# Two depthwise convolutions on one Trainium2 core: border rows through DRAM, or from tile to tile

## The chip, the cores and the metric

The program runs on one core of one Trainium2 chip. The metric is device time in microseconds of one execution; lower is better. A core has TensorE (PE, matrix products into PSUM), VectorE (DVE), ScalarE (ACT), GpSimd (POOL) and SyncE (SP), each with an instruction stream of its own, worked off in order and joined to the others by semaphores. DMAs are issued here from SyncE's stream, a few from ScalarE's; 16 DMA engines move the data. The issue of a DMA is an instruction too: in the trace it stands under "SPq" or "ACTq", with a duration of its own, and an engine's next instruction comes after it.

## The reference

The input x has 4 images of 96 channels of 128 x 128 values in fp32. Group norm is taken over 32 groups of 3 channels of an image. Cut to what is computed:

```
def _gn(v, G=32, eps=1e-05): ...            # (g - mean) / sqrt(var + eps) over 3 channels x 128 x 128

def _L0_conv_ref(x, w1, w3, w5, alpha):     # depthwise 1x1, 3x3 and 5x5, mixed with the input
    return alpha[0] * x + alpha[1] * out1 + alpha[2] * out3 + alpha[3] * out5

def _L1_conv_ref(x, w, b):                  # one 3x3 kernel for every channel, and a bias
    ...
x = x + _L0_conv_ref(_gn(x), ...)
x = x + _L1_conv_ref(_gn(x), ...)
return x
```

The first step, called X here, is one depthwise 5x5 convolution of the normalized input, with kernels that the program puts together itself. The second, Y, is a 3x3 convolution of the normalized sum.

## The kernel before

**Units.** The 32 groups are worked off in 16 units of two groups. In a unit each group holds half of the 128 partitions (64 each), and each half is laid out as image rows: a partition p of a half holds image row p (half image e = 0) and row p + 64 (e = 1) of 3 channels and 4 images. So a tile of a unit is 128 partitions x 4 images x 3 channels x 2 half images x 128 values.

**Convolution as products.** For a channel, a banded matrix (64 x 64) of weights along the image's rows is multiplied with the tile shifted by t columns, once for each of the 5 (X) or 3 (Y) horizontal taps t. The normalized values are kept as a high part in fp16 and a low part that is what the rounding left over; the weights too have two parts. A band times 64 rows of one half image leaves out what crosses from row 63 to row 64. Those rows come from the other half image, by a halo tile: for X 2 rows at each of 2 sides, for Y 1 row at each. `halo[X]` holds, for each half of the partitions, 60 rows: 3 parts (high, low, and high once more for the weights' low part) x 4 border rows x 5 taps. `halo[Y]` holds 18: 3 x 2 x 3. A row of 1580 fp16 elements (4 images x 3 channels x 132 columns, less 4) is stored once for each tap, moved by that many elements. One product with 60 (or 35) rows of halo weights then adds all that is missing to a channel's half image (`edge`, lines 423 to 432).

**Border rows before.** `edges_out` (lines 203 to 225) waits until high and low part of a unit are written (semaphores hi_done, lo_done) and stores the border rows to a scratch array in DRAM, in 8 DMAs for X (lines 216 and 217) and 4 for Y (lines 221 and 224). `edges_in` (lines 227 to 240) waits until they have landed, and until the products of the unit two before are done with the halo buffer (conv_done), and then reads from DRAM with overlapping rows, one element further for each tap: line 238, two DMAs for each unit. The semaphore halo_in tells TensorE.

**Order.** Nothing is scheduled by a program; the order on each engine is written out by hand. The loop has 18 periods (PERIODS). In period j TensorE does X of unit j and then Y of unit j - 2; ScalarE normalizes unit j + 1 for X and j - 1 for Y; GpSimd subtracts the rounded high part (low part, line 868) and adds a part of the results (line 877); VectorE takes products out of PSUM into the unit's own tile (line 698) and takes statistics (line 642). SyncE's stream in a period (lines 347 to 363): border rows of Y j - 2 out, three bands of unit j + 1, every second period two windows of bands to DRAM, border rows of Y in; two batches of stores or loads; border rows of X j + 1 out; another batch; border rows of X in; another batch. Loads come in odd periods, stores in even ones. Line 304 loads bands, line 285 stores windows, lines 251 and 264 load and store pairs of units. The last unit's Y borders are issued by ScalarE (lines 608 and 609). `halo_landed` (line 195) gives the count that halo_in has to reach, and the weights that fit the halo's rows are picked by GpSimd at the start (lines 882 to 894).

Of the kernel before, what the change touches and what calls it, by code (L numbers as in the profile page):

```python
# [5 lines left out]
def preact_conv_stack(nc: bass.Bass, x: bass.AP, w1: bass.AP, w3: bass.AP, w5: bass.AP, alpha: bass.AP,  # L6
# [19 lines left out]
    K5 = 5  # L26
# [27 lines left out]
    with ctx:  # L54
# [7 lines left out]
        edge_dram = [nc.dram_tensor(f"edge_scratch{s}", [2, 2, 3, 2, FAR[s], ROW], fp16, kind="Internal").ap() for s in (X, Y)]  # L62
# [74 lines left out]
        edges_landed = [sem(f"edges_landed{s}") for s in "XY"]  # L137
# [57 lines left out]
        def halo_landed(n):  # L195

            return 32 * (n // 2 + 1)
# [5 lines left out]
        def edges_out(eng, s, i):  # L203

            p = i % 2
            pitch = gn[s][0:1, 0, 0, 0, 0, 0, :].ap[0][0]
            eng.wait_ge(lo_done[s], NB * (i + 1))
            if split(s, i):
                eng.wait_ge(lo_split_done[s], 2)
            eng.wait_ge(hi_done[s], NB * (i + 1))  # L210
            for side in range(2):
                if s == X:
                    for g in range(2):
                        row = R * g + (0, R - 2)[side]
                        src = gn[s][row:row + 2, p, :, 1 - side, :, :, :].rearrange("r h b c w -> r h (b c w)")
                        eng.dma_start(edge_dram[s][p, g, 0:2, side, :, :].rearrange("h r e -> r h e"), src).then_inc(edges_landed[s], 16)
                        eng.dma_start(edge_dram[s][p, g, 2, side, :, :], src[:, 0, :]).then_inc(edges_landed[s], 16)
                else:
                    row = (0, R - 1)[side]
                    src = gn[s][row:row + 1, p, :, 1 - side, :, :, :]  # L220
                    eng.dma_start(edge_dram[s][p, :, 0:2, side, 0, :],
                                  bass.AP(src.tensor, src.offset, [[R * pitch, 2], [2 * ROW, 2], [1, ROW]]))\
                       .then_inc(edges_landed[s], 16)
                    eng.dma_start(edge_dram[s][p, :, 2, side, 0, :],
                                  bass.AP(src.tensor, src.offset, [[R * pitch, 2], [1, ROW]])).then_inc(edges_landed[s], 16)

        def edges_in(eng, s, i):

            p = i % 2
            taps = TAPS[s]  # L230
            rows = 2 * FAR[s]
            n = 3 * rows * len(taps)
# [722 lines left out]
```

## Time and profile before

| | |
|---|---|
| median of 2 runs | 418.74 us (414.94 and 422.53) |
| the profiled execution | 414.68 us; its span 412.9 us |
| busy share of the span | PE 77%, DVE 77%, ACT 74%, POOL 64% |
| matrix products | 5206 |
| instructions | 12579 |
| granted TensorE clock, mean | 0.921 |
| moved by DMA | 70.01 MB, 170 GB/s in the mean; HBM read 41.10 MB, written 28.09 MB |
| DMA issues for border rows | 128 (X out), 32 (X in), 64 (Y out), 32 (Y in), of which 6 by ScalarE |

How to read it: busy time counts the work of an engine and not the issue of DMAs, so SyncE has no share in this table, and its own rows have to be asked for. The chain that ended last goes by shares of the span 46% over DVE, 18% over PE, 11% over SyncE's issues, 10% over DMAs and 5% over ACT. A time given for an issue is what the issuing stream was occupied by it; the data land later.

### The profile page before, as it was taken

To read this page: it belongs to the slowest core of one execution; us is meant where nothing else is said; L and a number is where in the kernel's file an instruction comes from. 1 tells how busy PE (TensorE), PEld (TensorE's weight loads), DVE (VectorE), ACT (ScalarE), POOL (GpSimd) and SP (SyncE) were. 2 spreads that over 40 slices of the span, in tenths; PEclk is the share of its full clock that TensorE was granted. 3 is DMA by queue.
4 is the path that set the end of the run, shared out by engine and by line. 5 is a ranking of instruction groups with operands and counts; after the bars stand their busy time and mean duration, and the time that the engine had idled before them with its cause. 6 is when DMAs were issued, how large, how long until landed. Compare 5 with 4: busy or idle time off the path is not lost.

```text
span 412.9 us, 12579 instructions
## 1 busy us (share of the span) xinstructions
PE 317.1 (77%) x5206; PEld 277.2 (67%) x5206; DVE 318.3 (77%) x688; ACT 304.0 (74%) x372; POOL 262.2 (64%) x206
## 2 busy tenths in 40 slices
PE   2495849727979797979797879879698879897540
PEld 2363647616969797967696769877677669896320
DVE  7776989854778989877889596969798777699520
ACT  1317734199969999979798896999798979967320
POOL 6414525077867888868778585878686868855511
PEclk9997797995989999989898998999999999999685
DMA  7579495201887669667986789767977526701955
GB/s 156 157 194 250 126 238 127 74 6 50 205 213 198 187 175 219 149 186 207 219 198 176 198 207 217 200 184 182 208 183 215 157 77 185 197 23 47 275 164 152
DMA packets 113213, 70.01 MB, mean 170 GB/s; under 512 B 4732, under 2 KB 110084, under 8 KB 113156
## 3 DMA queue, kind: packets, MB, share of 16 engines
q1 hardware_dynamic: 106464, 65.90, 62.5%
q10 hardware_dynamic: 6692, 3.30, 3.1%
q8 instruction: 41, 0.67, 0.7%
q14 instruction: 16, 0.13, 0.1%
HBM read 41.10 MB, written 28.09 MB: 168 GB/s over the span
## 4 chain that ended last, share of the span: by engine, by line
DVE 46%; PE 18%; SPq 11%; DMA 10%; ACT 5%; issue 4%; ACTq 2%; POOL 1%; POOLq 0%; DVEq 0%
DVE xt L698 25%; PE ps L378 17%; DVE stats L642 17%; DMA haloX<-edge_scratch 4%; DMA xt<-in_x_dram 3%; SPq L264 2%; SPq L238 2%; ACT gn_f L552 2%; ACT cross L562 1%; SPq L304 1%; DMA edge_scratch<-gnY 1%; SPq L251 1%; ACTq L245 1%; SPq L245 1%; DMA edge_scratch<-gnX 1%
## 5 line engine op out<-in xcount | busy, mean ns | idle before, releaser
L378 PE MATMUL ps<-gnX,band 64*64 64x512 f16 x2880 | 189.6, 410 | 43.2 <-DVE xt L698 31.5
L378 PEld LDWEIGHTS ps<-gnX,band 64*64 64x64 f16 x2880 | 165.7, 189 | 61.3 <-issue 54.0
L698 DVE SCALAR_TENSOR_TENSOR xt<-ps,unscale,xt 128x512 f32<-128x512 f32 (+1 forms) x194 | 143.6, 748 | 40.6 <-PE ps L378 38.2
L868 POOL TENSOR_TENSOR gnX<-gn_f,gnX 128x768 f16<-128x768 f32 x60 | 92.7, 1545 | 53.1 <-ACT gnX L553 53.1
L552 ACT ACTIVATE gn_f<-xt,g_add,g_mul 128x768 f32<-128x768 f32 x120 | 122.1, 1018 | 4.9 <-DVE g_add L682 4.3
L642 DVE BATCH_NORM_STATS2 stats<-xt 128x6 f32<-128x384 f32 x256 | 121.1, 545 | 5.1 <-DMA xt<-in_x_dram 4.6
L378 PE MATMUL ps<-gnY,band 64*64 64x512 f16 x1728 | 107.2, 387 | 6.8 <-DVE xt L698 6.8
L868 POOL TENSOR_TENSOR gnY<-gn_f,gnY 128x768 f16<-128x768 f32 x60 | 92.7, 1545 | 30.8 <-ACT gnY L553 30.8
L378 PEld LDWEIGHTS ps<-gnY,band 64*64 64x64 f16 x1728 | 94.2, 187 | 15.0 <-issue 8.4
L877 POOL TENSOR_TENSOR xt<-xt,cross 128x512 f32<-128x512 f32 x47 | 61.7, 1314 | 47.4 <-ACT cross L562 47.2
L562 ACT ACTIVATE cross<-ps,unscale 64x512 f32<-64x512 f32 x94 | 64.2, 683 | 21.9 <-PE ps L378 20.2
L553 ACT ACTIVATE gnX<-xt,g_add,g_mul 128x768 f16<-128x768 f32 x64 | 64.6, 1014 | 1.1 <-DVE g_add L682 1.1
L553 ACT ACTIVATE gnY<-xt,g_add,g_mul 128x768 f16<-128x768 f32 x64 | 64.7, 1015 | 0.0
L531 ACT ACTIVATE std<-var,eps_t 128x8 f32<-128x8 f32 x19 | 5.7, 301 | 66.0 <-DVE var L665 65.9
L378 PE MATMUL ps<-haloX,halo_wX 60*64 60x512 f16 x192 | 21.3, 394 | 6.9 <-DMA haloX<-edge_scratch 6.9
L378 PE MATMUL ps<-haloY,halo_wY 35*64 35x512 f16 x192 | 20.1, 393 | 4.0 <-DMA haloY<-edge_scratch 4.0
L440 PEld LDWEIGHTS ps_s<-stats,ones_mean 64*64 64x64 f32 x76 | 6.4, 153 | 19.7 <-issue 10.2
L440 PE MATMUL ps_s<-stats,ones_mean 64*64 64x32 f32 x76 | 6.2, 235 | 17.3 <-DVE stats L642 16.5
L649 DVE TENSOR_REDUCE ps_s<-ps_s 128x8 f32<-128x32 f32 x19 | 3.8, 198 | 16.2 <-PE ps_s L440 16.2
L378 PEld LDWEIGHTS ps<-haloX,halo_wX 60*64 60x64 f16 x192 | 8.2, 108 | 9.4 <-DMA haloX<-edge_scratch 9.0
L378 PEld LDWEIGHTS ps<-haloY,halo_wY 35*64 35x64 f16 x192 | 7.9, 108 | 7.8 <-DMA haloY<-edge_scratch 5.7
L665 DVE TENSOR_REDUCE var<-ps_s 128x8 f32<-128x64 f32 x19 | 4.2, 223 | 9.0 <-PE ps_s L447 9.0
(78 smaller groups left out, 99.4 us busy)
## 6 DMA issues: line engine op xcount, KB each, us to landing
out_dram<-xt SPq DMA_DIRECT2D x56, 384.0 KB, 4.8
xt<-in_x_dram SPq DMA_DIRECT2D x48, 384.0 KB, 5.9
band<-diag_scratch SPq DMA_DIRECT2D x48, 160.0 KB, 2.9
haloX<-edge_scratch SPq DMA_DIRECT2D x32, 185.2 KB
xt<-in_x_dram SPq DMA_DIRECT2D x20, 192.0 KB, 4.1
xt<-in_x_dram ACTq DMA_DIRECT2D x12, 192.0 KB, 4.3
out_dram<-xt SPq DMA_DIRECT2D x12, 192.0 KB, 4.1
haloY<-edge_scratch SPq DMA_DIRECT2D x30, 55.5 KB
```

The costliest lines, as they stand in the source:

```text
L238: eng.dma_start(halo[s][R * g:R * g + n, p, :, :, :].rearrange("r b c w -> r (b c w)")[:, 0:EDGE], bass.AP(src.tensor, src.offset + taps[0 ...
L245: eng.dma_start(xt[HALVES[g], (n // 2) % NX, b, n % 2, :, :, :].rearrange("p c e w -> p (c e) w"), x[b, c:c + CG, :, :].rearrange("c (e p) ...
L264: eng.dma_start(out[b, c:c + 2 * CG, :, :].rearrange("c (e p) w -> p (c e) w", e=2), xt[HALVES[g], m % NX, b, :, :, :, :].rearrange("p u c ...
L378: mm = nc.tensor.matmul(ps[to, c, half, :], weights(rows, half), moving(rows, half), start=first, stop=last)
L440: nc.tensor.matmul(ps_s[rows, 0:8 * NB], ones_mean[rows, :], stats[rows, n % 2, :, :, :, :].rearrange("h s b e (d t) -> h (s b e d) t", d= ...
L552: nc.scalar.activation(gn_f[:, f_slot(s, i, b), :, :, :], src, ACT.Identity, **by)
L553: nc.scalar.activation(gn_hi[s][:, i % 2, :, b, :, PAD:PAD + W].rearrange("p e c w -> p c e w"), src, ACT.Identity, **by).then_inc(hi_done ...
L562: cr = nc.scalar.activation(cross[to, c, :, :].rearrange("p b w -> p (b w)"), ps[frm, c, 1, :], ACT.Identity, scale=unscale[frm, NU * CG:N ...
L642: st = nc.vector.bn_stats(stats[:, q_of(at, i) % 2, at, b, e, :], flat[:, SUB * e:SUB * (e + 1)])
L698: ev = nc.vector.scalar_tensor_tensor(out=here, in0=ps[frm, c, half, :].rearrange("h (b w) -> h b w", b=NB), scalar=unscale[rows, at:at + ...
L868: nc.gpsimd.tensor_tensor(gn_lo[s][:, i % 2, :, b, :, PAD:PAD + W].rearrange("p e c w -> p c e w"), gn_f[:, f_slot(s, i, b), :, :, :], gn_ ...
L877: nc.gpsimd.tensor_tensor(here, here, cross[:, c, :, :], ALU.add).then_inc(cross_added, 1)
```

## The change

`edges_out` and `edges_in` become one function, `edges`. It waits for the same semaphores (hi_done, lo_done, and conv_done for the buffer), and then issues one DMA for each half of the partitions, side, border row and part: the source is one partition's row in the fp16 tile, read 5 (or 3) times with an offset of one element each, the target 5 (or 3) partitions of the halo tile. The scratch array in DRAM and its semaphore are gone. The rows of the halo tile stand in another order (taps outermost, then part, side and row), so that the weights are picked in that order too, and the tile's filling with ones has to be waited for ahead of the first unit's borders. Where both functions were called, one call stands now, at the place of `edges_out`.

```diff
--- before.py
+++ after.py
@@ -59,7 +59,6 @@
             return ctx.enter_context(nc.semaphore(name))
 
         diag_dram = nc.dram_tensor("diag_scratch", [NK, WIN, RUN], fp16, kind="Internal").ap()
-        edge_dram = [nc.dram_tensor(f"edge_scratch{s}", [2, 2, 3, 2, FAR[s], ROW], fp16, kind="Internal").ap() for s in (X, Y)]
         k_w1 = sb("k_w1", [NK, 1])
         k_w3 = sb("k_w3", [NK, 3, 3])
         k_w5 = sb("k_w5", [NK, K5, K5])
@@ -134,7 +133,6 @@
         x_in = [[sem(f"x_in{r}b{b}") for b in range(NB)] for r in range(NX)]
         band_in = [sem(f"band_in{p}") for p in range(2)]
         stored = [sem(f"stored{r}") for r in range(NX)]
-        edges_landed = [sem(f"edges_landed{s}") for s in "XY"]
         halo_in = [[sem(f"halo_in{s}{p}") for p in range(2)] for s in "XY"]
         conv_done = [sem("conv1_done"), sem("conv2_done")]
         evac_done = [sem("evac1_done"), sem("evac2_done")]
@@ -192,52 +190,38 @@
 
             return sum(crossed(n, c) for n in range(i + 1) for c in range(CG))
 
-        def halo_landed(n):
-
-            return 32 * (n // 2 + 1)
+        def halo_landed(s, n):
+
+            return 192 * FAR[s] * (n // 2 + 1)
 
         def split(s, i):
 
             return (s, i) in ((X, 0), (Y, LAST))
 
-        def edges_out(eng, s, i):
+        def edges(eng, s, i):
 
             p = i % 2
-            pitch = gn[s][0:1, 0, 0, 0, 0, 0, :].ap[0][0]
+            taps = TAPS[s]
+            near = 2 * FAR[s]
             eng.wait_ge(lo_done[s], NB * (i + 1))
             if split(s, i):
                 eng.wait_ge(lo_split_done[s], 2)
             eng.wait_ge(hi_done[s], NB * (i + 1))
-            for side in range(2):
-                if s == X:
-                    for g in range(2):
-                        row = R * g + (0, R - 2)[side]
-                        src = gn[s][row:row + 2, p, :, 1 - side, :, :, :].rearrange("r h b c w -> r h (b c w)")
-                        eng.dma_start(edge_dram[s][p, g, 0:2, side, :, :].rearrange("h r e -> r h e"), src).then_inc(edges_landed[s], 16)
-                        eng.dma_start(edge_dram[s][p, g, 2, side, :, :], src[:, 0, :]).then_inc(edges_landed[s], 16)
-                else:
-                    row = (0, R - 1)[side]
-                    src = gn[s][row:row + 1, p, :, 1 - side, :, :, :]
-                    eng.dma_start(edge_dram[s][p, :, 0:2, side, 0, :],
-                                  bass.AP(src.tensor, src.offset, [[R * pitch, 2], [2 * ROW, 2], [1, ROW]]))\
-                       .then_inc(edges_landed[s], 16)
-                    eng.dma_start(edge_dram[s][p, :, 2, side, 0, :],
-                                  bass.AP(src.tensor, src.offset, [[R * pitch, 2], [1, ROW]])).then_inc(edges_landed[s], 16)
-
-        def edges_in(eng, s, i):
-
-            p = i % 2
-            taps = TAPS[s]
-            rows = 2 * FAR[s]
-            n = 3 * rows * len(taps)
-            eng.wait_ge(edges_landed[s], (128, 64)[s] * (i + 1))
             if i >= 2:
                 eng.wait_ge(conv_done[s], 4 * CG * (i - 1))
             for g in range(2):
-                src = edge_dram[s][p, g, 0, 0, 0:1, :]
-                eng.dma_start(halo[s][R * g:R * g + n, p, :, :, :].rearrange("r b c w -> r (b c w)")[:, 0:EDGE],
-                              bass.AP(src.tensor, src.offset + taps[0], [[ROW, 3 * rows], [1, len(taps)], [1, EDGE]]))\
-                   .then_inc(halo_in[s][p], 16)
+                for side in range(2):
+                    for j in range(FAR[s]):
+                        q = FAR[s] * side + j
+                        row = R * g + (R - FAR[s]) * side + j
+                        for u in range(3):
+                            at = R * g + near * u + q
+                            src = gn[s][row:row + 1, p, u % 2, 1 - side, :, :, :]
+                            to = halo[s][at:at + 1, p, :, :, :]
+                            eng.dma_start(bass.AP(to.tensor, to.offset, [[3 * near * to.ap[0][0], len(taps)], [1, EDGE]]),
+                                          bass.AP(src.tensor, src.offset + taps[0],
+                                                  [[src.ap[0][0], 1], [1, len(taps)], [1, EDGE]]))\
+                               .then_inc(halo_in[s][p], 16)
 
         def load_unit(eng, n, b, done):
             for g in range(2):
@@ -311,16 +295,15 @@
             load_band(0)
             for b in range(NB):
                 load_unit(sp, 1, b, x_unit_in[0])
-            edges_out(sp, X, 0)
+            sp.wait_ge(halo_ones, 1)
+            edges(sp, X, 0)
             sp.wait_ge(k_last_out, 16)
             win = diag_dram[C:NK, :, :]
             for rows in HALVES:
                 sp.dma_start(band3[rows, :], bass.AP(win.tensor, win.offset + (R // WIN - 1) * NM,
                                                      [[RUN, WIN], [-NM, R // WIN], [1, R * NM]])).then_inc(band3_in, 16)
             load_band(1)
-            edges_in(sp, X, 0)
             save_pair(1, k_out)
-            sp.wait_ge(halo_ones, 1)
             for b in range(NB):
                 load_unit(sp, 3, b, x_unit_in[2])
 
@@ -347,20 +330,15 @@
             for j in range(PERIODS):
                 y = j - LAG
                 if 0 <= y < LAST:
-                    edges_out(sp, Y, y)
+                    edges(sp, Y, y)
                 if 1 <= j < LAST:
                     load_band(j + 1)
                 if j % 2 == 0 and 2 <= j < NU - 2:
                     save_pair(j // 2 + 1, k_out)
-                if 0 <= y < LAST:
-                    edges_in(sp, Y, y)
                 in_and_out(j, (0, 1))
                 if j + 1 < NU:
-                    edges_out(sp, X, j + 1)
-                in_and_out(j, (2,))
-                if j + 1 < NU:
-                    edges_in(sp, X, j + 1)
-                in_and_out(j, (3,))
+                    edges(sp, X, j + 1)
+                in_and_out(j, (2, 3))
             unit_ready(LAST)
             for b in (0, 1):
                 store_unit(sp, LAST, b)
@@ -423,7 +401,7 @@
             def edge(s, i, c):
 
                 if c == 0:
-                    pe.wait_ge(halo_in[s][i % 2], halo_landed(i))
+                    pe.wait_ge(halo_in[s][i % 2], halo_landed(s, i))
 
                 def used(rows):
                     return slice(rows.start, rows.start + HROWS[s])
@@ -605,8 +583,7 @@
                     cross_over(y, 1)
             for c in range(2, NCROSS):
                 cross_over(LAST - 1, c)
-            edges_out(act, Y, LAST)
-            edges_in(act, Y, LAST)
+            edges(act, Y, LAST)
             for c in range(CG - 2, CG):
                 cross_over(LAST, c)
             act.wait_ge(evac_done[Y], CG * NU)
@@ -879,7 +856,7 @@
             mid = diag[:, R - 1 - PAD:R + PAD, :][:, ::-1, :]
             pool.wait_ge(picks_zero, 2)
             pool.wait_ge(k_step, 14)
-            pick_rows = pick_x[:, :, 0:HX].rearrange("k q (u s j t) -> k q u s j t", u=3, s=2, t=K5)
+            pick_rows = pick_x[:, :, 0:HX].rearrange("k q (t u s j) -> k q u s j t", u=3, s=2, t=K5)
             for q, side, js, rows in ((0, 1, 2, 0), (1, 1, 1, 0), (2, 0, 1, 4), (3, 0, 2, 3)):
                 for u in range(3):
                     m = K5 if u == 2 else 0
@@ -890,8 +867,8 @@
             for q, side, row in ((0, 1, 1), (1, 0, 3)):
                 for u in range(3):
                     m = K5 if u == 2 else 0
-                    at = 6 * u + 3 * side
-                    pk = nc.gpsimd.tensor_copy(pick_y[:, q, at:at + 3], mid[:, row, m + 1:m + 4])
+                    at = 2 * u + side
+                    pk = nc.gpsimd.tensor_copy(pick_y[:, q, at:HY:6], mid[:, row, m + 1:m + 4])
                 pk.then_inc(picks_ready, 1)
             nc.gpsimd.tensor_scalar(k_rest2[:, 0:1], k_b[:, :], k_inv[:, 0:1], 2.0 ** 7, ALU.mult, ALU.mult).then_inc(k_step, 1)
             pool.wait_ge(k_step, 15)
```

What this makes of SyncE's stream, first in an even period, with border rows of Y, bands, windows, stores and border rows of X (the name behind DMA is the target, then the source; then partitions and elements of the source or target). Before:

```order
L221 DMA edge_scratch<-gnY 2x2x1584 [waits hi_doneY,lo_doneY]
L224 DMA edge_scratch<-gnY 2x1584
...
L304 DMA band<-diag_scratch 128x1x640 [waits conv1_done,k_out]
...
L238 DMA haloY<-edge_scratch 18x1x1580 [waits conv2_done,edges_landedY]
...
L264 DMA out_dram<-xt 64x12x128 [waits cross_added,evac2_done]
...
L216 DMA edge_scratch<-gnX 2x2x1584 [waits hi_doneX,lo_doneX]
L217 DMA edge_scratch<-gnX 2x1584
...
L264 DMA out_dram<-xt 64x12x128 [waits cross_added,evac2_done]
L264 DMA out_dram<-xt 64x12x128
L238 DMA haloX<-edge_scratch 60x1x1580 [waits conv1_done,edges_landedX]
L238 DMA haloX<-edge_scratch 60x1x1580
```

The same stretch of SyncE's stream in the changed program:

```order
L221 DMA haloY<-gnY 3x1x1580 [waits conv2_done,hi_doneY,lo_doneY]
L221 DMA haloY<-gnY 3x1x1580 x11
L288 DMA band<-diag_scratch 128x1x640 [waits conv1_done,k_out]
L288 DMA band<-diag_scratch 128x1x640 x2
L269 DMA diag_scratch<-diag 6x8x710 x2
L248 DMA out_dram<-xt 64x12x128 [waits cross_added,evac2_done]
...
L221 DMA haloX<-gnX 5x1x1580 [waits conv1_done,hi_doneX,lo_doneX]
L221 DMA haloX<-gnX 5x1x1580 x23
L248 DMA out_dram<-xt 64x12x128 [waits cross_added,evac2_done]
```

The 12 issues of Y now stand together ahead of the bands, and the 24 of X in one run between the second and the third batch of stores; the wait for conv_done has moved ahead with them.

At the start, SyncE's stream from the borders of unit 0 on (L318 is the one band of Y, L304 the bands of unit 1). Before:

```order
L216 DMA edge_scratch<-gnX 2x2x1584 [waits hi_doneX,lo_split_doneX,lo_doneX]
L217 DMA edge_scratch<-gnX 2x1584
...
L318 DMA band<-diag_scratch 64x1x640 [waits k_last_out]
L318 DMA band<-diag_scratch 64x1x640
L304 DMA band<-diag_scratch 128x1x640 [waits k_first_out]
L304 DMA band<-diag_scratch 128x1x640 x2
L238 DMA haloX<-edge_scratch 60x1x1580 [waits edges_landedX]
L238 DMA haloX<-edge_scratch 60x1x1580
L285 DMA diag_scratch<-diag 6x8x710 x2
```

In the changed program:

```order
L221 DMA haloX<-gnX 5x1x1580 [waits lo_split_doneX,hi_doneX,lo_doneX,halo_ones]
L221 DMA haloX<-gnX 5x1x1580 x23
L303 DMA band<-diag_scratch 64x1x640 [waits k_last_out]
L303 DMA band<-diag_scratch 64x1x640
L288 DMA band<-diag_scratch 128x1x640 [waits k_first_out]
L288 DMA band<-diag_scratch 128x1x640 x2
L269 DMA diag_scratch<-diag 6x8x710 x2
```

The bands of Y and of unit 1 stand behind 24 issues where they stood behind 8.

## Rows read from the trace of the kernel before

**Rows 1.** Busy us (x instructions) by engine, clock, DMA share, GB/s; 110 to 310 us

```profile
110.00:310.00 200.00, 174.08 (x2974) 157.34 (x2970) 168.66 (x353) 179.52 (x214) 150.30 (x103) 0.96 0.78 195
```

**Rows 2.** SyncE's waits, 127 to 356 us: us in total, times, longest; five rows

```profile
SPq L238 <- DMA edge_scratch<-gnX: 11.6, 5, 2.7
...
SPq L210 <- ACT gnY L553: 0.4, 1, 0.4
```

**Rows 3.** Idle time of TensorE's weight loads before halo products: us, times; first X, then Y

```profile
  DMA haloX<-edge_scratch: 15.9, 10
  DMA haloY<-edge_scratch: 9.7, 6
```

**Rows 4.** Border issues by line: ns least/median/most, first and last start

```profile
L216 SPq DMA_DIRECT2D edge_scratch<-gnX x64: 245/259/1572, 24.2 to 351.0; - x64
L217 SPq DMA_DIRECT2D edge_scratch<-gnX x64: 245/259/1340, 24.5 to 351.3; - x64
L221 SPq DMA_DIRECT2D edge_scratch<-gnY x30: 502/552/1622, 68.6 to 369.0; - x30
L224 SPq DMA_DIRECT2D edge_scratch<-gnY x30: 494/515/1642, 69.2 to 369.5; - x30
L238 SPq DMA_DIRECT2D haloX<-edge_scratch x32: 772/820/1421, 30.5 to 354.5; - x32
L238 SPq DMA_DIRECT2D haloY<-edge_scratch x30: 731/786/1013, 74.5 to 372.0; - x30
```

**Rows 5.** Timeline of SyncE at 10 us (start, us): one partition, 8 runs

```profile
10.19 0.91 SPq L285 DMA_DIRECT2D diag_scratch<-diag  x1
```

**Rows 6.** Timeline of SyncE, 139 to 184 us: what is not border rows; two border issues

```profile
140.78 1.34 SPq L264 DMA_DIRECT2D out_dram<-xt  x2
...
146.33 1.87 SPq L304 DMA_DIRECT2D band<-diag_scratch  x3
...
149.95 3.05 SPq L251 DMA_DIRECT2D xt<-in_x_dram  x4
...
156.62 1.30 SPq L251 DMA_DIRECT2D xt<-in_x_dram  x2
...
162.41 1.35 SPq L251 DMA_DIRECT2D xt<-in_x_dram  x2
...
167.36 2.31 SPq L304 DMA_DIRECT2D band<-diag_scratch  x3
169.72 1.58 SPq L285 DMA_DIRECT2D diag_scratch<-diag  x2
...
173.32 4.38 SPq L264 DMA_DIRECT2D out_dram<-xt  x4
...
180.84 0.26 SPq L217 DMA_DIRECT2D edge_scratch<-gnX  x1
181.14 0.26 SPq L216 DMA_DIRECT2D edge_scratch<-gnX  x1
...
182.41 1.30 SPq L264 DMA_DIRECT2D out_dram<-xt  x2
```

**Rows 7.** Timeline of SyncE: first borders, the long wait, last borders of X

```profile
24.20 0.27 SPq L216 DMA_DIRECT2D edge_scratch<-gnX  x1
...
74.45 1.98 SPq L238 DMA_DIRECT2D haloY<-edge_scratch  x2
90.27 0.27 SPq L216 DMA_DIRECT2D edge_scratch<-gnX  x1
...
353.08 2.75 SPq L238 DMA_DIRECT2D haloX<-edge_scratch  x2
```

**Rows 8.** ScalarE's border issues of the last unit: ns least/median/most

```profile
L221 ACTq DMA_DIRECT2D edge_scratch<-gnY x2: 1198/1376/1553, 385.7 to 387.7; - x2
```

**Rows 9.** Page: all DMA packets; main queue's packets, MB, share of 16 engines

```profile
DMA packets 113213, 70.01 MB, mean 170 GB/s; under 512 B 4732, under 2 KB 110084, under 8 KB 113156
q1 hardware_dynamic: 106464, 65.90, 62.5%
```

## The prediction

> **What bounds the kernel now.** I first read the busy time by engine in the steady stretch from 110 to 310 us, because sums over the whole span mix start, steady state and end. No engine is full there: ScalarE is busy 179.5 of 200 us, TensorE 174.1, VectorE 168.7, GpSimd 150.3; the DMA engines stand at 0.78 [rows 1]. Nine units of 22.2 us pass in it. Engines that all stand near 0.85 wait for each other in a ring, and the question is what a lengthened step would do to that ring.
>
> So the next view is one that the busy table leaves out: the queue of SyncE, which only issues DMAs. From 127 to 356 us it waited for something in five rows, from 11.6 us (its second issue of a border waits for the first one's data to land in DRAM) down to 0.4, 18.0 us in all of 229 [rows 2]. The rest, 211 us, it was issuing or between two issues. By that view the issuing queue is the fullest resource of this program, at 92%. The third view shows what hangs on it: before products with halo weights the weight load of TensorE stood idle 15.9 us in 10 places for X and 9.7 in 6 for Y, until a halo had landed [rows 3].
>
> The change takes transfers off that queue and puts more on it. Whether it pays is decided by the price of one issue on SyncE.
>
> **What is removed.** A unit of X has 8 issues to DRAM and 2 back, a unit of Y has 4 and 2. In every unit one wait of the queue goes (rows landed in DRAM), and the landing behind it.
>
> **What is added.** The loops of `edges` count 2 halves x 2 sides x 2 rows x 3 parts = 24 issues for a unit of X, and 12 for Y. Ten become 24, six become 12. They stand in one run on SyncE, and behind them stand the stores or loads, the next unit's bands and the next border rows; TensorE waits for all 24 at its first halo product. Each is a transfer of one partition's row into 5 (X) or 3 (Y) partitions that lie 12 or 6 apart.
>
> **Price of one issue.** No row has just this shape; these are the nearest. Cheapest: two rows of neighbouring partitions, 0.26 us [rows 4] (L216 and L217). The same number of rows with partitions 64 apart: 0.55 and 0.52 (L221, L224). Border rows into the halo tile, 18 or 60 rows of 1580 elements: 0.79 and 0.82 (L238). Six partitions of 8 runs each: two in 1.58, 0.79 [rows 6] (L285). One partition in 8 runs, the only transfer that like the new ones has a single partition on one side and splits its row: 0.91 [rows 5]. So the price lies between 0.26 and 0.91. The cheap row has neighbouring partitions on both ends and two rows, and the new transfers have neither; I take the middle between L224 (few rows, partitions apart, 0.52) and L238 for Y (same row length, same kind of target, 0.79), that is 0.65 us, for X and Y alike. Between two issues lie 0.04 us: one starts at 180.84 and lasts 0.26, the next starts at 181.14 [rows 6].
>
> **The other issues of the queue.** In the two units from 140.78 to 183.71 there are nine rows of bands, windows, loads and stores, 24 issues that last 1.34 + 1.87 + 3.05 + 1.30 + 1.35 + 2.31 + 1.58 + 4.38 + 1.30 = 18.48 us, or 0.77 each [rows 6]. From the first border rows of X (24.20 us) to the last ones of unit 15 the program has 163 of them (2 of band3, 45 bands, 14 saves, 8 + 48 loads, 46 stores): 163 x (0.77 + 0.04) = 132 us.
>
> **The sum.** The queue now has, up to the last border rows of X, 16 units of X and 13 of Y: 384 + 156 = 540 issues x (0.65 + 0.04) = 372.6 us. With the 132 us this is 504.6 us, while the kernel before was through that stretch from 24.20 to 355.83 [rows 7], in 331.6. The queue gets no rest, so it sets the time. To this come:
> - the start, 24.2 us, where nothing changes;
> - a wait at the start: SyncE sat from 76.43 to 90.27 until the rows of unit 3 were normalized [rows 7]. The queue arrives later now, but what it waits for also hangs on a halo that lands later. Between 0 and 13.8 us I take half, 7 us;
> - the end after the last X border: 412.9 - 355.8 = 57.1 us. Y 13 and Y 14 stand there, 12 issues each, 8.3 us instead of 6 issues and a landing, and the last Y unit on ScalarE's queue. There an issue cost 1.20 to 1.55 us before [rows 8]; 12 issues at 0.65 and one landing would be about what four issues, a landing and two issues were. I add 2 us; bounds -2 and +8;
> - what lies around the span: 414.7 - 412.9 = 1.8 us.
>
> 24.2 + 504.6 + 7 + 57.1 + 2 + 1.8 = 596.7 us. That is against the profiled execution of 414.7; the median of the two runs, 418.7, lies 4 us above it, which is nothing beside this. Forecast: **597 us**, 1.43 times as long.
>
> What goes away is covered: the landing in DRAM and the idle time of TensorE (25.6 us in all) [rows 3] drop out of a ring that no longer sets the time. TensorE, ScalarE and VectorE get idle time of some 12 us in every unit, and the traffic of the DMA engines thins out. The picks that GpSimd now lays down in another order are the same number of copies at the start: nothing.
>
> The Trainium skill says, on the page DMA: Bandwidth & Descriptors, under Issuing engines are not separate DMA queues, that the time a sequencer takes to start a DMA is usually small beside the DMA itself. By that rule issues bound nothing and rival 1 would come. The trace does not agree for this kernel: a queue that waits only 18 of 229 us [rows 2] is bound by its issues.
>
> **Rival 1: the issue is cheap, and it gets faster.** If a transfer of five rows costs what L216's costs, 0.26, the 540 issues take 162 us, and with 132 the queue needs 294 of the 331.6 us it had. Then the shorter path counts: halos land earlier, and the 25.6 us of TensorE's idle time [rows 3] shrink. At best the queue's stretch falls by most of that, some 23 us: 392 us. For it: 128 of the 250 border issues of before cost this on the same queue, with rows of the same length. Against: every other transfer that steps over partitions or splits a row costs double and more. It decides from 0.31 us down: there 24.2 + 132 + 540 x 0.35 + 7 + 57.1 + 2 + 1.8 gives the time of before. Chance 0.10.
>
> **Rival 2: the issue is cheap, but few DMA engines carry it.** The packets between 2 and 8 KB number 113156 - 110084 = 3072, just the number of border rows in the program of before: a row goes whole, as one packet, so a transfer of five rows can use five of the 16 engines at most. If they were always the same, the fullest would carry 24 + 12 rows of 3160 bytes in a unit, 114 KB. The main queue's 65.90 MB took 62.5% of 16 x 412.9 us [rows 9], 62.7 us per MB: 7.1 us in 22.2, 0.32. Without the old borders, 14% of the bytes by the page's list of issues, the 0.78 of [rows 1] are 0.67. Together 0.99: full, and the gain of rival 1 is gone. Time as before, 415 us. On the choice of engines the Trainium skill (same page, Queues, rings and completion order, and the section after it on the semaphore's increment by 16) says that a hardware queue takes the lowest-numbered ones; no row here shows which. Chance 0.03.
>
> **Rival 3: the issue costs what the one-partition transfer costs.** At 0.91, 540 x 0.95 = 513 us, and the sum is 737 us. For it: it is the one row with a single partition on a side. Against: it is one instruction, with 8 runs. Chance 0.07.
>
> **How the numbers follow.** The forecast's case, an issue between 0.40 and 0.82 with the queue as the bound, gets 0.80. Its time is 540 us for each us of price: at 0.52 it is 527 us, at 0.82 it is 688; 480 stands for 0.43. The range 480 to 690 holds nearly all of this case, and leaves the three rivals out, 0.20 together. A measurement of this kernel can tell about 2% from no change. Faster by over 2%: rival 1 mostly, 0.09. Within 2% (410 to 427 us): rival 2 and the edge of rival 1, 0.04. Slower by over 2%: 0.87.
>
> **What would show it.** The new issues' median on SyncE is the number to read first: 0.65, with 0.52 to 0.82 for the forecast. The queue should have hardly a wait from 100 us on, 36 border issues in every unit, and a unit should take (18.48 + 24 x 0.04 + 72 x 0.69) / 2 = 34.6 us instead of 22.2. TensorE should stand idle before halo products for over 10 us in each unit, where it had 25.6 in all. The chain of waits should run mainly along SyncE's issues and not along VectorE. Wrong would be: a median under 0.35 (rival 1, or 2 if landings take longer than 5 us); issues at 0.65 and yet long waits of the queue, which would mean that landing, not issuing, is slow; a long wait of border rows for conv_done, which is in the queue earlier than before, with stores and loads behind it.

## The result, and the profile after

The changed kernel takes 638.91 us in the median (636.25 to 640.70, 11 runs), the kernel before 418.36 in the runs beside it (10). The ratio is 1.528, 95% interval 1.523 to 1.533: slower by half. Ratios, here and below, leave out runs more than 1.5% above the fastest of the same kernel. The forecast was 597 in 480 to 690; direction and bound came as forecast, the size fell short by 42 us.

The page of the changed kernel: the span, busy time by engine, and the chain of work that ended last.

```profile
span 635.4 us, 12873 instructions
PE 359.2 (57%) x5206; PEld 270.4 (43%) x5206; DVE 319.9 (50%) x688; ACT 303.9 (48%) x372; POOL 262.7 (41%) x206
SPq 69%; DVE 9%; issue 6%; DMA 5%; ACT 4%; ACTq 2%; PE 2%; POOL 1%; POOLq 0%; DVEq 0%
SPq L221 53%; SPq L248 7%; SPq L235 5%; DMA xt<-in_x_dram 4%; DVE xt L675 4%; SPq L288 3%; DVE stats L619 2%; PE ps L356 2%; ACT gn_f L530 2%; ACTq L221 2%; ACT gnX L531 1%; DMA haloY<-gnY 1%; DVE gn_f L690 1%; SPq L269 1%; ACT cross L540 1%
```

VectorE, ScalarE and GpSimd do the work they did, in a longer span. The chain, which ran 46% over VectorE, now runs 69% over issues of SyncE, 53% over the new line alone. The stretch of [rows 1] after the change: the engines' busy us, TensorE's granted clock and the DMA share.

```profile
110.00:310.00 200.00, 117.52 (x1810) 91.54 (x1802) 102.40 (x218) 120.22 (x143) 99.14 (x68) 0.83 0.41 99
```

TensorE, VectorE, ScalarE and GpSimd are at 50 to 60%, and the DMA engines' share fell from 0.78 to 0.41. Nothing that the table of engines shows is full. Now the border issues by line (ns least/median/most), and SyncE's only wait between 127 and 560 us, which answer to [rows 4] and [rows 2].

```profile
L221 SPq DMA_DIRECT2D haloX<-gnX x384: 646/646/1627, 24.0 to 573.1; - x192
L221 SPq DMA_DIRECT2D haloY<-gnY x180: 642/642/1537, 94.9 to 595.5; - x180
L221 ACTq DMA_DIRECT2D haloY<-gnY x12: 662/854/1469, 606.9 to 617.8; - x12
SPq L248 <- DVE xt L675: 2.3, 2, 1.3
```

Of the three numbers behind a line of issues, the middle one is the median: the new issue costs 0.65 us, and in 433 us the queue waited 2.3. TensorE's weight loads waited for X's halo in every unit, 10.8 us in the mean, where [rows 3] has 15.9 us in all and counts each pause twice (who waited for whom: us, times, longest):

```profile
PEld ps L356 <- DMA haloX<-gnX: 172.7, 16, 14.2
```

Two units of SyncE's timeline (start, us):

```profile
321.58 8.49 SPq L221 DMA_DIRECT2D haloY<-gnY  x12
330.18 1.86 SPq L288 DMA_DIRECT2D band<-diag_scratch  x3
332.08 1.62 SPq L269 DMA_DIRECT2D diag_scratch<-diag  x2
333.80 4.73 SPq L248 DMA_DIRECT2D out_dram<-xt  x4
338.67 18.57 SPq L221 DMA_DIRECT2D haloX<-gnX  x24
357.35 4.39 SPq L248 DMA_DIRECT2D out_dram<-xt  x4
361.85 9.54 SPq L221 DMA_DIRECT2D haloY<-gnY  x12
371.49 1.86 SPq L288 DMA_DIRECT2D band<-diag_scratch  x3
373.40 3.91 SPq L235 DMA_DIRECT2D xt<-in_x_dram  x4
377.41 16.70 SPq L221 DMA_DIRECT2D haloX<-gnX  x24
...
397.27 8.61 SPq L221 DMA_DIRECT2D haloY<-gnY  x12
```

Two units take 397.27 - 321.58 = 75.69 us, against 69.1 forecast and 44.4 before. Borders are 53 of them. A run of 24 takes 16.70 us behind loads and 18.57 behind stores, and four stores take 4.73 where 0.77 each was reckoned.

### The profile page after: what moved, and what is told of

The parts are those of the page before. It is cut to its first block, busy times and chain, and to the rows that moved or that the text cites. A ratio compares the mean times of both kernels' runs of the same rounds, so it can differ in the third digit from the quotient of the medians.

```text
span 635.4 us, 12873 instructions
## 1 busy us (share of the span) xinstructions
PE 359.2 (57%) x5206; PEld 270.4 (43%) x5206; DVE 319.9 (50%) x688; ACT 303.9 (48%) x372; POOL 262.7 (41%) x206
## 4 chain that ended last, share of the span: by engine, by line
SPq 69%; DVE 9%; issue 6%; DMA 5%; ACT 4%; ACTq 2%; PE 2%; POOL 1%; POOLq 0%; DVEq 0%
SPq L221 53%; SPq L248 7%; SPq L235 5%; DMA xt<-in_x_dram 4%; DVE xt L675 4%; SPq L288 3%; DVE stats L619 2%; PE ps L356 2%; ACT gn_f L530 2%; ACTq L221 2%; ACT gnX L531 1%; DMA haloY<-gnY 1%; DVE gn_f L690 1%; SPq L269 1%; ACT cross L540 1%
## 5 line engine op out<-in xcount | busy, mean ns | idle before, releaser
L356 PE MATMUL ps<-gnX,band 64*64 64x512 f16 x2880 | 207.9, 444 | 34.0 <-DVE xt L675 18.0
L356 PEld LDWEIGHTS ps<-gnX,band 64*64 64x64 f16 x2880 | 162.3, 194 | 80.8 <-issue 74.7
L356 PE MATMUL ps<-gnY,band 64*64 64x512 f16 x1728 | 116.5, 417 | 13.5 <-DVE xt L675 13.5
L356 PE MATMUL ps<-haloX,halo_wX 60*64 60x512 f16 x192 | 22.8, 546 | 166.7 <-DMA haloX<-gnX 166.7
L356 PEld LDWEIGHTS ps<-gnY,band 64*64 64x64 f16 x1728 | 89.0, 190 | 35.4 <-issue 23.3
L356 PEld LDWEIGHTS ps<-haloX,halo_wX 60*64 60x64 f16 x192 | 4.9, 128 | 173.6 <-DMA haloX<-gnX 172.7
L356 PE MATMUL ps<-haloY,halo_wY 35*64 35x512 f16 x192 | 18.6, 431 | 27.2 <-DMA haloY<-gnY 27.2
L425 PE MATMUL ps_s<-stats,ones_var 64*64 64x96 f32 x76 | 7.7, 279 | 1.4 <-DVE stats L635 1.4
## 6 DMA issues: line engine op xcount, KB each, us to landing
haloX<-gnX SPq DMA_DIRECT2D x384, 15.4 KB
```

The costliest lines, as they stand in the source:

```text
L356: mm = nc.tensor.matmul(ps[to, c, half, :], weights(rows, half), moving(rows, half), start=first, stop=last)
```

## The experiments

The theory was that the time is the sum of SyncE's issues. Three things had to be told apart: whether it is issues or data; why an issue costs 0.65; and where the 42 us come from.

**Half of X's issues to another queue.** The call `edges(sp, X, j + 1)` gets the half to issue, and ScalarE's stream one line:

```diff
-                    edges(sp, X, j + 1)
+                    edges(sp, X, j + 1, (0,) if j >= 2 else (0, 1))
...
                     normalize(Y, j - 1, (0, 1, 2))
+                    edges(act, X, j + 1, (1,))
```

> The changed kernel, but from unit 3 on the 12 border issues of X for the second half of the partitions go to ScalarE's queue, behind the third activation pair of Y. Same transfers, same data. Theory QUEUE (the time is SyncE's issues, one after the other): a unit takes SyncE (18.5 + 24 x 0.04 + 48 x 0.69) / 2 = 26.3 us, or 28 with what the stores cost more; 13 units x 8.3 us are saved: 639 - 108 = 531 us, between 515 and 550, if ScalarE (18 us of work in a unit and 12 x 0.7 to 0.85 us more) stays under 28. Rival PILE-UP (the few DMA engines that carry five rows at a time are full): the two queues feed the same engines, so 639 stays, 620 to 640. Rival LANDING (TensorE waits for slow landings and not for issues): about 639 too.

Measured: 552.38 us (552.10 to 552.99), 87 us less than the changed kernel with the same transfers, and 2 us above the range. So the rows do move faster when their issue is shared; PILE-UP and LANDING, both near 639, are out. ScalarE paid 0.71 us an issue, and the waits show what it costs there (who waited for whom: us, times, longest):

```profile
L221 ACTq DMA_DIRECT2D haloX<-gnX x156: 666/706/2710, 121.3 to 486.1; - x156
ACT cross L540 <- issue: 69.0, 8, 11.5
PE ps L356 <- ACT cross L540: 73.2, 9, 16.0
```

The Trainium skill says, on the page Perfetto Trace Analysis under DMA Optimizations, that where descriptor generation is the bottleneck, spreading DMAs over the issuing engines may help. This run agrees that spreading them helps, 552 against 639.

**One part of three.** The loop runs over one part from unit 2 on, and the count that TensorE waits for is lowered to match. The other two parts of the halo stay those of an earlier unit, so the output is another one.

```diff
-                        for u in range(3):
+                        for u in range(3 if i < 2 else 1):
```

> The changed kernel, but from unit 2 on only one of the three parts of the border rows is copied (the low part and the second copy of the high part stay as they were two units before, so the sum is another one): 8 issues for X instead of 24, 4 for Y instead of 12. The path from tile to tile without its price, so to speak. Theory QUEUE: 312 issues of 0.69 us fewer in the stretch, 639 - 215 = 424, less some 10 at the end, unless another engine holds it: 400 to 425. If the shorter path (no wait for DRAM) is worth something, it ends below the kernel before, 395 to 410; if the ring of the engines sets the time again, at 410 to 420. Rival OTHER (the long time has to do with TensorE's lower clock or the order of waits and not with the number of issues): over 500.

Measured: 427.04 us (424.32 to 429.05), 1.018 times the kernel before (1.010 to 1.025). That is 2 us above the range for QUEUE (400 to 425). The long time goes with the border issues, and OTHER is out; rows and issues fell together here, and the runs that move all rows with their issue shared (above) or out of DRAM (below) tell the two apart. But a third of the rows, without DRAM and its wait, is still no faster than all of them by way of DRAM. SyncE's queue had waits of 5.0 us in all from 127 to 360 us, and its issues cover 223 of these 233 us, so it was full again with 12 border issues in a unit; what the shorter path is worth with a queue to spare was not measured.

**Twelve shapes on an idle queue.** Behind the last store of the kernel before, 12 groups like this one:

```diff
+            for k in range(8):
+                sp.dma_start(hrow(5 * k, 1, 1, 5), grow(8 * k, 0, 0, 0, 1, 5, EDGE)).then_inc(probe_done, 16)
+            gap(16)
```

> The kernel before, with 12 groups of 8 more DMAs on SyncE's queue behind the last store, when nothing else runs; each group waits for the one before to land. All go from the fp16 tile to the halo tile, rows of 1580 elements unless said. Groups in order: (a) one partition into 5, 12 apart, as in the changed kernel; (b) one into 5 side by side; (c) one into 3, 6 apart; (d) one into 2, 12 apart; (e) one into 2 side by side; (f) one into 4, 12 apart; (g) 5 neighbouring partitions into 5; (h) 2 neighbouring into 2; (i) 2 partitions 64 apart into 2, 64 apart; (j) one into one; (k) one into 16 side by side; (l) 2 neighbouring into 10. What makes an issue cost 0.65 and not 0.26 us? Theory SPLIT: that a partition's row is read several times, so that the transfer has a dimension more: then a to f, k and l cost 0.5 to 0.8 and g, h, i, j 0.23 to 0.35, whatever the distance. Rival APART: that the partitions lie apart: then a, c, d, f and i cost 0.5 or more, and b, e, g, h, j, k, l about 0.26. Rival COUNT: the number of rows that is not a power of two: a, b, c, g, l are dear, the others cheap. Rival BUSY: the price is that of a busy machine: then all are cheap here.

Groups a, b, c, d, g, h, i, j, k and l (ns least/median/most):

```profile
L386 SPq DMA_DIRECT2D haloX<-gnX x8: 646/646/775, 417.8 to 422.8; - x8
L389 SPq DMA_DIRECT2D haloX<-gnX x8: 646/646/647, 425.1 to 429.9; - x8
L392 SPq DMA_DIRECT2D haloX<-gnX x8: 642/642/687, 432.1 to 437.0; - x8
L395 SPq DMA_DIRECT2D haloX<-gnX x8: 562/563/597, 439.0 to 443.3; - x8
L404 SPq DMA_DIRECT2D haloX<-gnX x8: 655/655/721, 457.5 to 462.4; - x8
L407 SPq DMA_DIRECT2D haloX<-gnX x8: 568/569/647, 464.6 to 469.0; - x8
L410 SPq DMA_DIRECT2D haloX<-gnX x8: 472/472/498, 470.7 to 474.4; - x8
L413 SPq DMA_DIRECT2D haloX<-gnX x8: 701/702/787, 476.0 to 481.3; - x8
L416 SPq DMA_DIRECT2D haloX<-gnX x8: 576/589/590, 483.1 to 487.6; - x8
L419 SPq DMA_DIRECT2D haloX<-gnX x8: 610/690/998, 491.0 to 496.4; - x8
```

All four theories fell. The distance of the targets is nothing (a and b), splitting a row is nothing (b and g), and an idle machine does not make it cheap. Nor is the price a hold-up by earlier transfers: in group a the first of the eight, with nothing in flight before it, took 0.78 and the last 0.65. COUNT had the order almost right (2, 4 and 16 rows below 3 and 5, but one row highest); it is worth 0.08, though, not 0.4. From tile to tile nothing cost less than 0.47, not even one row to one row (j). So the rows at 0.26 [rows 4] had something that none of these has: DRAM on one side.

**Ten shapes with DRAM on one side.** The same with a scratch array.

> As the first set of shapes: the kernel before with groups of 8 more DMAs on SyncE's queue behind the last store, whole rows of 1584 elements, now with a scratch array in DRAM on one side. Groups in order: (1) 2 neighbouring partitions to two rows side by side in DRAM, as in the kernel before for X; (2) the same to rows apart in DRAM; (3) 2 partitions 64 apart to rows side by side; (4) 64 apart to rows apart, as before for Y; (5) one partition to one row; (6) 4 neighbours to 4 rows side by side; (7) 5 to 5 side by side; (8) two rows in DRAM to 2 neighbouring partitions; (9) 5 rows to 5 partitions; (10) 2 partitions to 2 partitions, tile to tile. From tile to tile no shape cost under 0.47 us, while X's issue to DRAM cost 0.26 in the kernel before. Theory SIDE BY SIDE: what is cheap is a DRAM side that is one piece: groups 1, 3, 5, 6 cost 0.23 to 0.35, 2 and 4 about 0.5, 10 about 0.57. Rival STEP: partitions 64 apart are what made Y dear: 3 and 4 cost 0.5, 1 and 2 0.26. Rival STORE: any border store is cheap when nothing else runs: 1 to 7 at 0.25 to 0.35. Groups 8 and 9 tell whether loads are as cheap; by all theories 7 costs more than 6 if 5 is dearer than 4.

Groups 1, 3, 5, 7, 9 and 10:

```profile
L391 SPq DMA_DIRECT2D probe_scratch<-gnX x8: 244/253/253, 416.9 to 419.0; - x8
L397 SPq DMA_DIRECT2D probe_scratch<-gnX x8: 452/452/572, 423.7 to 427.3; - x8
L403 SPq DMA_DIRECT2D probe_scratch<-gnX x8: 225/243/244, 434.0 to 436.0; - x8
L409 SPq DMA_DIRECT2D probe_scratch<-gnX x8: 248/295/297, 441.2 to 443.5; - x8
L415 SPq DMA_DIRECT2D haloX<-probe_scratch x8: 248/295/297, 448.8 to 451.1; - x8
L418 SPq DMA_DIRECT2D haloX<-gnX x8: 562/563/641, 452.9 to 457.2; - x8
```

Two rows to DRAM cost 0.25, the same two rows to another tile 0.56; five rows 0.30 (to or from DRAM) against 0.65. Whether the DRAM rows lie side by side made no difference (group 2 as group 1). Partitions 64 apart add 0.20: STEP was right on that, and it accounts for most of what Y's issues cost more before (0.52 and 0.55 against 0.26).

**More issues, but from DRAM.** The kernel before, its two reads of a unit replaced by one for each row:

```diff
+                for r in range(3 * rows):
+                    at = R * g + r * len(taps)
+                    eng.dma_start(halo[s][at:at + len(taps), p, :, :, :].rearrange("r b c w -> r (b c w)")[:, 0:EDGE],
+                                  bass.AP(src.tensor, src.offset + r * ROW + taps[0], [[1, len(taps)], [1, EDGE]]))\
```

> The kernel before, border rows by way of DRAM as there, but read back row by row: 24 issues for a unit of X and 12 for Y, each one row of the scratch array 5 (or 3) times into neighbouring partitions, instead of two issues for all of them. So the queue has the issues of the changed kernel and those that store the rows besides: 48 in a unit of X and Y together where the changed kernel has 36. In the second run of shapes 5 rows from DRAM into 5 partitions cost 0.295 us an issue, while 5 from tile to tile cost 0.65. Theory KIND (the price belongs to transfers with a tile on both sides): 0.30 in the loop too; the stretch up to X's last borders is 24 + 154 (all others, as measured in the changed kernel) + 88 (stores of rows, with gaps) + 540 x 0.34 = 450 us, some 10 us of waits and 57 to 60 at the end: 515 us, 495 to 535; faster than the changed kernel though it issues more. Rival COUNT (each issue of a row read several times costs 0.65 wherever it comes from): 24 + 154 + 88 + 373 + 70 = 709, over 690. Rival HOP (what counts is the way over DRAM and not the issues): at most 10 us from the kernel before, 410 to 430.

Measured: 540.27 us (540.20 to 541.34). The issue in the loop, and SyncE's longest wait from 127 to 480 us:

```profile
L240 SPq DMA_DIRECT2D haloX<-edge_scratch x384: 248/295/1407, 30.4 to 480.9; - x192
SPq L240 <- DMA edge_scratch<-gnX: 15.9, 7, 2.9
```

KIND was right on the price, 0.295 for the same five copies of a row, and 48 issues in a unit are 99 us faster than 36 from tile to tile. The time is 5 us above my range (495 to 535): up to X's last borders the queue waited 21 us for landings, where I allowed 10, and an issue with its gap came to 0.37 us in the mean, where I reckoned 0.34. HOP and COUNT are out.

**Two rows in one issue.** The loop over j goes; source and target get both rows:

```diff
+                        eng.dma_start(bass.AP(to.tensor, to.offset, [[to.ap[0][0], FAR[s] * len(taps)], [1, EDGE]]),
+                                      bass.AP(src.tensor, src.offset + taps[0],
+                                              [[src.ap[0][0], FAR[s]], [1, len(taps)], [1, EDGE]]))\
```

> The changed kernel with two border rows of X in one issue: from 2 neighbouring partitions, 5 times each, into 10 partitions side by side (halo rows in the order of the kernel before, taps innermost); 12 issues for a unit of X instead of 24, Y's 12 stay. The same bytes from tile to tile, the same rows, the same packets. In the run of shapes this form cost 0.69 an issue. Theory QUEUE: 192 issues of 0.69 us fewer, the other 192 cost 0.04 more: 639 - 132 + 8 = 515 us, 500 to 530. Rival BYTES (the rows themselves, through few DMA engines, set the time): 639, or more, as two engines then carry what five did. Rival PER-ROW (an issue costs by the rows it moves, the price grows with 10 rows under load): 580 to 640.

Measured: 566.84 us (566.04 to 571.18), 72 less than the changed kernel with half of X's issues; above QUEUE's range by 37 us, and below those of PER-ROW and BYTES.

```profile
L219 SPq DMA_DIRECT2D haloX<-gnX x192: 617/990/1756, 24.0 to 503.5; - x192
```

The same form cost 0.69 alone (group l, where it went to and fro between 0.61 and 1.00 within its eight issues); in the loop the median is 0.99. So an issue of ten rows is dearer under load, and part of the saving is lost; why was not shown. That the queue was held up because few DMA engines carried the ten rows would explain it. The Trainium skill (DMA: Bandwidth & Descriptors, Why a DMA increments its semaphore by 16 and not by 1) says that the number of engines is the largest, up to 16, that divides the outer count of both sides; with 2 and 10 that would be two engines. No run here shows the engines one by one.

**The stores' bytes.** Each store writes 2 of its 12 runs of 128 values in a partition, so that most of the output is left out:

```diff
-                eng.dma_start(out[b, c:c + 2 * CG, :, :].rearrange("c (e p) w -> p (c e) w", e=2),
+                eng.dma_start(out[b, c:c + 2 * CG, :, :].rearrange("c (e p) w -> p (c e) w", e=2)[:, 0:2, :],
```

> The changed kernel, but each store of a pair of units writes only the first channel's two half images instead of 12 (64 KB instead of 384; most of the output is not written). As many issues, in the same order, with the same waits. The sum was short by 42 us of what was measured; in the trace stores' issues cost 1.16 us in the mean where I had 0.77 for all others, and the first border issues behind them 1.3 to 1.6 instead of 0.65. Theory FULL (issues wait while the bytes of transfers before them are taken up): stores fall to 0.6 to 0.7, the first borders to 0.65: 639 - 23 - 12 = 604, between 595 and 615. Rival INTRINSIC (a store's issue is dear for its form or place): stores stay over 1.1 and the time at 630 to 640.

Measured: 602.64 us (601.23 to 604.90), 36 less than the changed kernel with as many issues, and within FULL's range (595 to 615). First its stores, then those of the changed kernel:

```profile
L248 SPq DMA_DIRECT2D out_dram<-xt x56: 595/612/1269, 183.7 to 573.4; - x56
L248 SPq DMA_DIRECT2D out_dram<-xt x56: 647/1179/1719, 183.2 to 608.8; - x56
```

Same place, same count: 1.18 falls to 0.61 with a sixth of the bytes. The 24 borders behind four stores, 18.57 us above, take 17.09 here. So an issue's duration holds a part that goes with the size of what was issued before it, as FULL said. Bytes and runs fell together, and which of the two counts was not told apart.

**The same stores, spread out.** Loads and stores go two by two between X's borders.

```diff
-                in_and_out(j, (0, 1))
+                in_and_out(j, (0,))
...
+                        if between and n in (2, 4, 6):
+                            between[n // 2 - 1]()
```

> The changed kernel, in another order on SyncE alone: the loads or stores of a unit, which stood four and four in a row, go two by two between X's border issues (2, then 6 borders, 2, 6 borders, 2, 12 borders, 2). The same instructions. In the changed kernel a store's issue takes 1.18 us in the median where it took 0.66 before, and the first border issues behind four stores 1.63 and 1.26 instead of 0.65. Theory FULL (an issue is held up while the big transfers before it have not been taken up by the DMA engines): spread out, stores fall towards 0.66 and the first borders to 0.65, some 5 us in an even period and 1 to 2 in an odd one: 600 us, between 592 and 615. Rival INTRINSIC (stores are dearer because of the rows from tile to tile beside them): 639, and stores stay at 1.1 to 1.2.

Measured: 625.64 us (624.76 to 629.43), 13 less and not 39, which is above FULL's range (592 to 615) and below INTRINSIC's 639. The stores' median did fall, to 0.668. But the six borders behind a pair of stores take 5.05 us instead of 4.1:

```profile
L252 SPq DMA_DIRECT2D out_dram<-xt x56: 647/668/1626, 178.8 to 596.7; - x56
326.49 2.03 SPq L252 DMA_DIRECT2D out_dram<-xt  x2
328.63 5.05 SPq L225 DMA_DIRECT2D haloX<-gnX  x6
```

Whatever is issued next bears the hold-up. Another order mostly moves it.

**Borders ahead of stores, in the kernel before.** In even periods X's borders go out before the first four stores.

```diff
-                in_and_out(j, (0, 1))
+                if j % 2:
+                    in_and_out(j, (0, 1))
                 if j + 1 < NU:
                     edges_out(sp, X, j + 1)
+                if j % 2 == 0:
+                    in_and_out(j, (0, 1))
```

> The kernel before, in another order on SyncE's queue in even periods: X's border rows go out ahead of the first four stores and not behind them, and come in behind these four and ahead of the other four. The same issues. In the kernel before SyncE's queue waited 18 of 229 us and TensorE 25.6 us for halos; stores are not urgent, border rows are. Theory QUEUE (the order on a nearly full issuing queue decides when a halo lands): X's halos land 3 to 4 us earlier in every even period, of which some is lost to the next bound: 400 to 412 us, faster than both kernels. Rival RING (the engines, ScalarE at 90% above all, set the period whatever the halo does): 415 to 420, no change.

Measured: 421.00 us in the median of all runs against 422.19, ratio 0.996 (0.991 to 1.002): no change, as RING had it. But RING is not shown by it, because TensorE waited for halos no less than before. Its weight loads, in the kernel before and then in this run:

```profile
PEld ps L378 <- DMA haloX<-edge_scratch: 9.0, 5, 2.4
PEld ps L378 <- DMA haloY<-edge_scratch: 5.7, 4, 3.8
PEld ps L384 <- DMA haloX<-edge_scratch: 15.0, 5, 5.0
PEld ps L384 <- DMA haloY<-edge_scratch: 14.8, 7, 4.9
```

In the run of shapes, whose main part is the kernel before, the same waits were 15.4 and 9.3. For X the pauses now come every 44 us or so, at every second unit, and are longer there, and Y has more of them than before. So the order moved the waits and did not shorten them; what sets the time of the kernel before, queue or engines, stays open. No version beat it.

## Why the prediction was right, and where not

- **The bound: right.** SyncE's queue had no rest (2.3 us of 433) and the chain ran along it. Rivals 1 and 2 went with a cheap issue, which did not come; rival 3 with 0.91.
- **The price: right in size, wrong in reason.** 0.65 was forecast, 0.646 and 0.642 came. I had laid it between rows by distance of partitions and splitting of rows. Neither counts: a tile on both sides does (0.56 to 0.70 against 0.25 to 0.30). No row of the trace before had a tile on both sides, and I did not say so. The number came out of an interpolation between two rows that are dear for other reasons (L224 for its partitions 64 apart, L238 for reasons not shown), so that it hit was luck.
- **Mis-sized: the other issues, and the first borders behind them.** The 163 others were taken at the 0.77 us they cost before, and all 540 borders at the undisturbed price. In the changed order four stores stand in a row behind and ahead of long runs: the two units shown take 75.7 us instead of 69.1. Added up over SyncE's timeline from 24.0 to 573.8 us, the borders' issues take 392 us with their gaps (372.6 forecast), and the others with all that lies between, but for the wait at the start, 148 (132 forecast); of these, 44 stores took 1.16 each, gaps included. The run with small stores is 36 us shorter, so most of it goes with the size of the stores.
- **Small terms.** The wait at the start was 9.8 us (7 forecast), the end after X's last border 635.4 - 573.75 = 61.7 (59.1). The 0.77 us of the other issues was read too high: a row of [rows 6] that stands for several issues holds the gaps between them, so 15 of 24 gaps of 0.04 were counted twice, 4 us in 163 issues.
- **A misreading.** The 25.6 us of [rows 3] add waits of the weight loads and of the products, which are the same pauses seen twice; 14.7 are real (9.0 for X and 5.7 for Y in the weight loads). At its best, rival 1 was therefore priced too low in time, by some 10 us.
- **The rule weighed.** By the two units shown, 36 border issues are 26.7 of the 37.8 us of a unit (53.3 of 75.7). In the run of shapes, group a's last issue ends at 423.5 and the next group, which waits for the landing, starts at 425.1, so an issue of 0.65 us stands beside 1.6 us until the data are there. The Trainium skill (DMA: Bandwidth & Descriptors, Issuing engines are not separate DMA queues) says that the time to start a DMA is usually small beside the DMA itself. The trace does not agree for these transfers.

## What to carry to other kernels

Count the issues of a queue for each period, multiply by a measured price, and set that beside the period, before the bytes: an issuing queue stands in no table of busy engines. A border of 9 to 15 KB moved straight from tile to tile can cost more than the detour over DRAM, if it needs more issues of a dearer kind. When a price is taken from neighbouring rows, look first at which memory lies at either end.

## What the runs showed of the hardware that was not expected

An issue with a tile at both ends costs 0.56 to 0.70 us for 1 to 16 rows (0.47 where both ends step 64 partitions), one with DRAM at one end 0.24 to 0.30 for 1 to 5 rows; partitions 64 apart add 0.20 towards DRAM. An issue's recorded duration includes being held up by what was issued earlier: a store of 384 KB took 1.18 us in the median behind runs of borders, 0.67 when the stores were spread out, and one of 64 KB in the same place 0.61; and the hold-up falls on whichever issue comes next. Why a read of 60 rows from DRAM costs 0.82 where 5 rows cost 0.30 stays open.
